# A graph-attention kernel: the opening's statistics placed ahead of the folds of the attention vectors, and the weight loads split over two queues

### What is the reference?

```python
h = jnp.maximum(_layernorm(x, axis=-1), 0.0)
h = jnp.einsum('ni,hif->hnf', h, W)
s1 = jnp.einsum('hnf,hf->hn', h, a1)
s2 = jnp.einsum('hnf,hf->hn', h, a2)
scores = jax.nn.leaky_relu(s1[:, :, None] + s2[:, None, :], negative_slope=0.2)
scores = jnp.where(adj[None] > 0, scores, NEG_BIG)
att = jax.nn.softmax(scores, axis=-1)
out = jnp.einsum('hnm,hmf->hnf', att, h)
return x + jax.nn.elu(jnp.transpose(out, (1, 0, 2)).reshape(N, 512))
```

### What was edited?

VectorE computes statistics and scale for tiles 0 and 1 first, then makes the folds, then computes the statistics of tile 2. The scratch of the folds moves from the two buffers of the normalised tiles to the two buffers that the scan uses. Half of the weight loads, and both loads of attention vectors, are issued by ScalarE at its start; SyncE issues the other half. TensorE waits for weights and folds only ahead of its first product with the weights.

```diff
--- before.py
+++ after.py
@@ -126,8 +126,8 @@
         hn_t = sb("hn_t", [P, 2, D], F32)
         row_sb = sb("row_sb", [P, 3, ROW], F32)
         s2_top = sb("s2_top", [P, H], F32)
-        left1 = sb("left1", [P, WORDS], F32)
-        left2 = sb("left2", [P, WORDS], F32)
+        left = sb("left", [P, 2, WORDS], F32)
+        left1, left2, fold_sb = left[:, 0, :], left[:, 1, :], left
         keys = sb("keys", [P, PAIR, SLOTS], F32)
         keys_i = sb("keys_i", [P, PAIR * SLOTS], I32)
         col_i = sb("col_i", [P, PAIR * SLOTS], I32)
@@ -300,12 +300,10 @@
                     sp.dma_start(x_sb[:, (r + 2) % 3, :], rows(x, t + 2)).then_inc(x_landed[(r + 2) % 3], 16)
             for t in range(2):
                 sp.dma_start(x_sb[:, t, :], rows(x, t)).then_inc(x_landed[t], 16)
-            for k in range(KT):
+            for k in range(KT // 2):
                 for half in range(2):
                     sp.dma_start(w_sb[:, k, half, 0:HALF].rearrange("p (h f) -> p h f", f=F),
                                  w_view[:, k, half]).then_inc(w_landed, 16)
-            sp.dma_start(a_sb[:, 0, :], a1.rearrange("h f -> (h f)").partition_broadcast(P)).then_inc(a1_landed, 16)
-            sp.dma_start(a_sb[:, 1, :], a2.rearrange("h f -> (h f)").partition_broadcast(P)).then_inc(a2_landed, 16)
 
             each_tile(sp, load, 0)
 
@@ -479,6 +477,13 @@
                     nc.scalar.copy(row_sb[:, to, HF:ROW], h_ps[b][:, 1, HALF:HALF + H])
                     nc.scalar.copy(row_sb[:, to, 0:HF].rearrange("p (s w) -> p s w", s=2),
                                    h_ps[b][:, :, 0:HALF]).then_inc(h_copied, 1)
+
+            act.dma_start(a_sb[:, 0, :], a1.rearrange("h f -> (h f)").partition_broadcast(P)).then_inc(a1_landed, 16)
+            act.dma_start(a_sb[:, 1, :], a2.rearrange("h f -> (h f)").partition_broadcast(P)).then_inc(a2_landed, 16)
+            for k in range(KT // 2, KT):
+                for half in range(2):
+                    act.dma_start(w_sb[:, k, half, 0:HALF].rearrange("p (h f) -> p h f", f=F),
+                                  w_view[:, k, half]).then_inc(w_landed, 16)
 
             act.wait_ge(pool_const, 17)
             act.wait_ge(var_done, 1)
@@ -566,22 +571,6 @@
             nc.vector.scalar_tensor_tensor(out=column[0:2, :], in0=high_bit[:], scalar=ident[0:2, 1:2], in1=low_bits[:],
                                            op0=ALU.mult, op1=ALU.add).then_inc(dve_const, 1)
 
-            dve.wait_ge(w_landed, 16 * 2 * KT)
-            dve.wait_ge(a1_landed, 16)
-            dve.wait_ge(a2_landed, 16)
-            done = WEIGHED + 3
-            for k in range(KT):
-                for s in range(2):
-                    scratch = hn[:, s, :]
-                    nc.vector.tensor_tensor(scratch.rearrange("p (s w) -> p s w", s=2), w_sb[:, k, :, 0:HALF],
-                                            a_sb[:, s, :].rearrange("p (s w) -> p s w", s=2),
-                                            ALU.mult).then_inc(dve_const, 1)
-                    dve.wait_ge(dve_const, done + 1)
-                    nc.vector.tensor_reduce(w_sb[:, k, s, HALF:HALF + H], scratch.rearrange("p (h f) -> p h f", h=H),
-                                            AX_X, ALU.add).then_inc(dve_const, 1)
-                    dve.wait_ge(dve_const, done + 2)
-                    done += 2
-
             def settle(n):
 
 
@@ -613,14 +602,14 @@
                 dve.sem_inc(extract_begun, 1)
                 nc.vector.max(top[:, 0:8], words[:]).then_inc(step, 1)
                 dve.wait_ge(step, 1)
-                nc.vector.match_replace(left1[:], top[:, 0:8], words[:], 0.0).then_inc(step, 1)
+                nc.vector.match_replace(left1, top[:, 0:8], words[:], 0.0).then_inc(step, 1)
                 dve.wait_ge(step, 2)
                 dve.sem_inc(words_read, 1)
-                nc.vector.max(top[:, 8:16], left1[:]).then_inc(step, 1)
+                nc.vector.max(top[:, 8:16], left1).then_inc(step, 1)
                 dve.wait_ge(step, 3)
-                nc.vector.match_replace(left2[:], top[:, 8:16], left1[:], 0.0).then_inc(step, 1)
+                nc.vector.match_replace(left2, top[:, 8:16], left1, 0.0).then_inc(step, 1)
                 dve.wait_ge(step, 4)
-                nc.vector.max(top[:, 16:24], left2[:]).then_inc(step, 1)
+                nc.vector.max(top[:, 16:24], left2).then_inc(step, 1)
                 settle(5)
 
             def decode(t0):
@@ -757,9 +746,9 @@
                     split(0, UNROLL)
                     dve.wait_ge(words_packed, T)
                     choose(0, 0, False)
-                if has(-1):
-                    scale_shift(t + 1, r + 1, has(1))
-                if has(-2):
+                if has(-1) and has(1):
+                    scale_shift(t + 1, r + 1, True)
+                if has(-2) and has(1):
                     statistics(r + 2, landed(i, r, -2, 3))
                 if has(1):
 
@@ -776,6 +765,24 @@
             statistics(0, 16)
             scale_shift(0, 0, False)
             statistics(1, 16)
+            scale_shift(1, 1, False)
+
+            dve.wait_ge(w_landed, 16 * 2 * KT)
+            dve.wait_ge(a1_landed, 16)
+            dve.wait_ge(a2_landed, 16)
+            done = WEIGHED + 3
+            for k in range(KT):
+                for s in range(2):
+                    scratch = fold_sb[:, s, :]
+                    nc.vector.tensor_tensor(scratch.rearrange("p (s w) -> p s w", s=2), w_sb[:, k, :, 0:HALF],
+                                            a_sb[:, s, :].rearrange("p (s w) -> p s w", s=2),
+                                            ALU.mult).then_inc(dve_const, 1)
+                    dve.wait_ge(dve_const, done + 1)
+                    nc.vector.tensor_reduce(w_sb[:, k, s, HALF:HALF + H], scratch.rearrange("p (h f) -> p h f", h=H),
+                                            AX_X, ALU.add).then_inc(dve_const, 1)
+                    dve.wait_ge(dve_const, done + 2)
+                    done += 2
+            statistics(2, 16)
             each_tile(dve, node_step, 1)
 
             def weigh_part(b, c0, c1):
@@ -988,6 +995,9 @@
                 if has(1):
 
                     b = (r + 1) % 2
+                    if not has(2):
+                        pe.wait_ge(w_landed, 16 * 2 * KT)
+                        pe.wait_ge(dve_const, WEIGHED + 3 + 4 * KT)
                     pe.wait_ge(hn_t_done, t)
                     if has(3):
                         pe.wait_ge(h_copied, t - 2)
@@ -1025,8 +1035,7 @@
                     last.then_inc(words_packed, 1)
 
             pe.wait_ge(pool_const, 17)
-            pe.wait_ge(w_landed, 16 * 2 * KT)
-            pe.wait_ge(dve_const, WEIGHED + 3 + 4 * KT)
+            pe.wait_ge(dve_const, WEIGHED + 3)
             each_tile(pe, node_step, 1)
 
             def expand(t, r, used):
```

### What does the profiler show before the change?

How to read it: one execution, slowest core, us unless ns; L and a number is a source line. 1 busy time by engine, 2 the same in 40 slices (tenths; PEclk the granted TensorE clock), 3 DMA queues, 4 the chain that set the end, 5 groups by cost and what they waited for, 6 DMA issues and landing times.

```text
span 1053.5 us, 18727 instructions
## 1 busy us (share of the span) xinstructions
PE 802.7 (76%) x5385; PEld 634.1 (60%) x5385; DVE 815.1 (77%) x2299; ACT 838.1 (80%) x1923; POOL 461.4 (44%) x504
## 2 busy tenths in 40 slices
PE   0677666776777677727988989888988898988796
PEld 0454444454554455426777777777777777777675
DVE  5588788888888888876677877777788777877775
ACT  0988888888888888836888878888888888887774
POOL 2000000000000000036777777777777777777770
PEclk9998888888898888867999989999999999999988
DMA  9899999999999999646788888888888888888882
GB/s 309 347 415 416 416 416 416 417 417 416 416 417 417 416 417 415 259 146 207 235 275 273 271 262 261 282 274 266 263 287 278 262 262 285 277 264 264 284 266 88
DMA packets 95972, 331.17 MB, mean 314 GB/s; under 512 B 15808, under 2 KB 15808, under 8 KB 95936
## 3 DMA queue, kind: packets, MB, share of 16 engines
q1 hardware_dynamic: 57504, 202.92, 49.6%
q0 software_dynamic: 38432, 127.83, 37.8%
HBM read 305.33 MB, written 25.36 MB: 314 GB/s over the span
## 4 chain that ended last, share of the span: by engine, by line
DMA 31%; POOL 26%; issue 21%; DVE 12%; ACT 5%; PE 3%; SPq 1%; ACTq 0%; DVEq 0%; POOLq 0%
POOL adj_sb L410 26%; DMA adj_sb<-in_adj 23%; DMA adj_sb<-node_table,index 6%; DVE adj_sb L783 4%; DMA x_sb<-in_x 2%; ACT mask L462 1%; ACT hn L451 1%; PE psum L1068 1%; PE psum L1070 1%; ACT row_sb L480 1%; ACT hn_t L467 1%; DMA a_sb<-in_L_gnn_a 1%; DVE back L741 1%; DVE hn L576 1%; DVE w_sb L580 1%
## 5 line engine op out<-in xcount | busy, mean ns | idle before, releaser
L410 POOL DMA_INDIRECT adj_sb<-node_table,index x432 | 429.4, 994 | 147.0 <-issue 135.8
L1068 PE MATMUL psum<-adj_sb,mask 128*128 128x256 f32 x864 | 271.2, 396 | 67.3 <-DVE adj_sb L783 67.3
L462 ACT ACTIVATE mask<-adj_sb 128x6144 bf16<-128x6144 int32 x48 | 255.6, 5325 | 59.8 <-DMA adj_sb<-in_adj 59.8
L498 ACT ACTIVATE adj_sb<-adj_sb 128x64 f32<-128x64 f32 x1152 | 285.2, 336 | 1.6
L1070 PE MATMUL psum<-adj_sb,mask 128*128 128x264 f32 x864 | 268.6, 393 | 0.0
L1068 PEld LDWEIGHTS psum<-adj_sb,mask 128*128 128x128 f32 x864 | 160.8, 194 | 108.9 <-DVE adj_sb L783 61.4
L996 PE MATMUL psum<-w_sb,hn_t 128*128 128x264 f32 x768 | 217.3, 444 | 0.0
L396 POOL DMA_DIRECT2D node_table<-row_sb x48 | 26.0, 543 | 418.7 <-ACT row_sb L480 418.7
L783 DVE TENSOR_TENSOR adj_sb<-adj_sb,psum 128x1024 f32<-128x1024 f32 x144 | 192.8, 1394 | 16.0 <-ACT psum L510 16.0
L996 PEld LDWEIGHTS psum<-w_sb,hn_t 128*128 128x128 f32 x768 | 165.2, 221 | 58.9 <-issue 24.8
L1070 PEld LDWEIGHTS psum<-adj_sb,mask 128*128 128x128 f32 x864 | 167.8, 194 | 24.0
(11 more groups left out here) (151 smaller groups left out, 1266.6 us busy)
## 6 DMA issues: line engine op xcount, KB each, us to landing
adj_sb<-in_adj SPq DMA_DIRECT2D x48, 3072.0 KB, 18.3
x_sb<-in_x SPq DMA_DIRECT2D x96, 256.0 KB, 5.5
node_table<-row_sb POOLq DMA_DIRECT2D x48, 260.0 KB, 6.1
adj_sb<-node_table SPq DMA_DIRECT2D x48, 256.0 KB, 4.7
out<-out_sb SPq DMA_DIRECT2D x48, 256.0 KB, 4.9
adj_sb<-node_table,index POOLq DMA_INDIRECT x432, 4.3
w_sb<-in_L_gnn_W SPq DMA_DIRECT2D x8, 128.0 KB, 3.4
a_sb<-in_L_gnn_a SPq DMA_DIRECT2D x2, 256.0 KB, 6.2
```

The source lines that it names most:

```text
L410: nc.gpsimd.indirect_dma_start(gath[r % 3][:, c, :], None, table, bass.IndirectOffsetOnAxis(index[:, r % 2, c:c + 1], 0)).then_inc(gathere ...
L462: nc.scalar.activation(mask[:, r % 2, :], adj_sb[:, r % 3, :], ACT.Relu, accum_out=adj_sum[:, bass.ds(t, 1)]).then_inc(mask_done, 1)
L498: last = nc.scalar.mul(piece, piece, gath[b][:, c, HF + head:HF + head + 1])
L1068: nc.tensor.matmul(to[:, 0, 0:HALF], one_hot, gath[b][:, c, 0:HALF], start=(c == 0), stop=(c == OWN))
```

### What were the times without the change?

| | |
|---|---|
| time, median of 3 runs | 1060.12 us (1054.3 to 1063.05) |
| the profiled execution | 1055.09 us, span 1053.5 us |
| VectorE busy | 815.1 us (77%) |
| ScalarE busy | 838.1 us (80%) |
| TensorE busy | 802.7 us (76%) |
| GpSimd busy | 461.4 us (44%) |
| HBM read and written | 305.33 MB and 25.36 MB |
| loads of adjacency tiles | 48 of 3072 KB, median 18.3 us from issue to landing |

### What was predicted before the run?

The prediction took DMA transfers to bound the node stage (416 GB/s). Closing the idle gap, 3.1 us, plus 1.0 us for the split loads gave 4.1 us, 0.4%, edge stage untouched: 1056.0 us, range 1050 to 1061.

### What happened to the run time?

Run time went down by 0.51%.

The changed kernel took 1052.52 us (median of 19 runs, 1047.49 to 1060.19) against 1057.66 us of the kernel before (19 runs, 1054.3 to 1063.62). The ratio is 0.9949, 95% interval 0.9931 to 0.9967: 0.5% less, about 5 us. (The ratios in this document are estimated from all runs; they can differ by about 0.001 from the quotient of two medians.) The profiled execution has a span of 1047.3 us.

What follows compares the result with a forecast made beforehand.

Steps and rivals of the forecast that it cites:

- a gap of 3.1 us: Opening of the node stage: DMA idle 0.60 + 1.78 + 0.68 = 3.1 us as the first two adjacency tiles run out; closes.
- that one load: Node stage opening: third adjacency tile, issued only at 30.19 us behind a load of x awaiting the first normalised tile.
- most of this lead was slack: Node stage masks: the mask comes 9 us earlier, but most of that is slack; only DMA idle time can be won.
- the second mask at 27.5 us: Node stage opening: folds from about 14.5 to 26 us, then third tile's statistics, hold it until about 27.5 us; no new gap.
- the split: Weight loads on two queues: first adjacency tile issued some 3 us earlier, only 0.8 us idle from 8 to 12; counted 0.8 to 1.3 us.
- The level: Whole kernel time after the change: 1056.0 us predicted, range 1050 to 1061.
- the 4.1 forecast: Total gain, all in the node stage: 3.1 + 1.0 = 4.1 us, 0.4%; edge stage untouched.
- The strongest way to a slower kernel: Node stage opening: late weights, folds ending beyond 33 us, second mask held, new gap of old size plus 2 us: 1062 us.

### Why was the prediction right?

Main cause: the kernel is 0.5% faster (1052.52 against 1057.66 us) because the DMA engines, which set the pace of the whole first stage, no longer run dry between 26 and 32 us. There the kernel before moved 144 to 286 GB/s in two of three 2 us stretches and 43 GB/s in the third, and the changed kernel moves 409 to 430. The smaller part of the gain comes earlier: over the first 12 us the rate is 205 GB/s instead of 183. With all stretches to 60 us counted the changed kernel has moved 2.07 MB more, 0.26 MB of it in the first 12 us, and 2.07 MB at 416 GB/s are 5.0 us; the last mask of the stage starts 4.68 us earlier. In eight profiled executions of seven kernels the bytes moved in the first 60 us told the start of the last mask within 0.6 us. Of the 4.68 us, 3.35 came with VectorE's new order alone, all loads left on SyncE's queue (0.9969 times the time of the kernel before, 0.9941 to 0.9997); the split of the loads alone, in the old order, gave 1.56 (1.0003, 0.998 to 1.0025, so that the time by itself does not show it).

- The prediction said that the third adjacency tile, issued behind a load of x that waits for the first normalised tile, would be issued near 14 us and close a gap of 3.1 us. It is issued at 13.85 us instead of 30.19, and no gap is left. The size was read from the idle share, 3.1 us; the order alone gave 3.35. The share misses the low rate at both edges of a gap: between 30 and 32 us the share was 0.66 and the rate 144 GB/s, a third of the steady rate. The three rates fall short of 416 GB/s by 130, 373 and 272, so that by missing bytes the stretches lack (130 + 373 + 272) x 2 / 416 = 3.7 us.
- The prediction put the gap down to that one load. This step was incomplete. With the third tile issued early and the statistics left late, the gap came back at 34 to 38 us, since all three buffers were full and the first mask, begun at 29.99 us, had to free one; the last mask came only 1.63 us earlier. The early statistics do two things: they let the third tile be issued in time and the first mask start in time. The first by itself gave 1.63 us, and the remaining 1.72 of the 3.35 us came only with both; the second was not run by itself. The number held because the change does both, which the prediction had not reasoned out.
- The prediction said that the masks would come 9 us earlier and that most of this lead was slack. That held: the second mask came 8.3 us earlier and the last one 4.68. With seven repeated statistics instructions put ahead of the first statistics in the changed kernel, so that these began 5.80 us later, the second mask started 4.45 us later and the last mask 0.32 us later; that kernel took 0.9969 times the time of the kernel before (0.9948 to 0.999). The slack is finite: with sixteen such instructions, and the first statistics 13.27 us later, the second mask started at 40.43 us, a gap opened at 44 to 50 us, and the kernel was no faster than before (1.0022, 0.9994 to 1.0051).
- The prediction had the second mask at 27.5 us, held by the folds and the statistics of the third tile behind them. It started at 28.50 us and was held by its tile: ScalarE had waited 1.26 us for the transfer. The folds ran from 14.32 to 25.86 us, as forecast.
- The prediction gave the split 0.8 to 1.3 us; its share is 1.3 us on top of the order (436.59 against 435.26 us) and 1.56 us alone. The reason given was wrong, so that the number was luck. The first adjacency tile was to be issued 3 us earlier; it was issued 1.0 us earlier (6.55 against 7.58 us), since SyncE needed 4.66 us for its four weight loads, as long as for eight before, and was spared only the two loads of attention vectors. The split changes the rates instead: from 8 to 12 us four executions with the split, in the new order and in the old one, moved 280 to 284 GB/s, and four without it 153 to 171, while the two stretches from 2 to 6 us fell from 269 and 246 GB/s in the kernel before to 200 and 181 in the changed one. Over the first 12 us this comes to 205 GB/s against 181 with the new order alone, which is worth 0.7 us; the first mask started 1.74 us earlier (20.28 against 22.02 us). What makes up the rest, and whether the second queue or the earlier place of the attention vectors raises the rate, is open.
- The level was 3.5 us off, 1056.0 us against 1052.52. The forecast was taken from the kernel before at 1060.12 us, the median of three runs; over 19 runs it took 1057.66 us, which is 2.5 us of the miss. The other 1.0 us is in the gain, 5.1 us against the 4.1 forecast, and lies within the interval of the ratio, some 2 us to either side.
- The Trainium skill (DMA: Bandwidth & Descriptors, section "Issuing engines are not separate DMA queues") says that issuing from several engines at once "will only save the time on the sequencer it takes to initiate the DMA". Here even that was saved only in small part: in four executions with the split, four weight loads took SyncE 3.69 to 4.68 us and ScalarE 4.22 to 4.74 us to issue, against 4.49 to 4.66 us for all eight on one queue in four executions without it.
- The strongest way to a slower kernel, weights that land late and folds that end beyond 33 us, did not happen: the folds were not held by a transfer at all, but began behind the scale and shift of the second tile, which end near 14.3 us.
- Behind the last mask the profiled executions show scatter only. From there to the end they take 610.6 to 619.4 us, with no order in the opening's favour, and two executions of the kernel before differ by 5.5 us in span with 0.3 us between their last masks.

### What carries over to other kernels?

In a stage that the DMA engines bound, price a change of the opening by the bytes that it gets moved by the time the pace is steady, not by how much earlier an engine starts: a first mask 9.8 us earlier was worth 4.7 us. Count a gap by its missing bytes at the steady rate rather than by its idle share, and before giving it to one late load, ask which load comes next and which buffer that one needs. When effects are smaller than the scatter of the whole time, find an event that ends the stage and repeats well; here, in two executions of one kernel, it repeated within 0.3 us where the whole span moved by 5.5 us.

### What did the runs show of the hardware?

- Eight weight loads of 128 KB took SyncE 4.66 us to issue in the kernel before. With four on SyncE and four on ScalarE, in the kernel after, both queues took as long for half the number: 4.66 us and 4.74 us, the longest single issue 2.64 us instead of 0.76, and from issue to landing 6.3 to 8.7 us instead of 3.2 to 4.3. The timelines of the two kernels, and then the traces by source line, in ns for the issue, of the kernel before and of the kernel after:

```profile
1.85 4.66 SPq L305 DMA_DIRECT2D w_sb<-in_L_gnn_W  x8
```

```profile
1.85 4.66 SPq L305 DMA_DIRECT2D w_sb<-in_L_gnn_W  x4
1.86 4.74 ACTq L485 DMA_DIRECT2D w_sb<-in_L_gnn_W  x4
```

```profile
L305 SPq DMA_DIRECT2D w_sb<-in_L_gnn_W x8: 428/507/760, 1.9 to 6.0; - x8
```

```profile
L485 ACTq DMA_DIRECT2D w_sb<-in_L_gnn_W x4: 456/778/2643, 1.9 to 4.0; - x4
```

- These pieces are 256 bytes in HBM. The Trainium skill (DMA: Bandwidth & Descriptors, section "Specifications") gives at least 512 bytes as what line rate needs. The trace agrees in direction: from 4 to 6 us, with little but weights in flight, the kernel before moved 246 GB/s at a share of 1.10, and from 2 to 6 us, with weights and vectors in flight, the kernel after moved 200 and 181 GB/s at a share of 0.83 and 0.98, against 416 GB/s later; the runs do not separate the piece size from the rest of the mixture.
- A stretch can be busy and slow. In the changed kernel with sixteen more statistics instructions ahead of the first statistics, the DMA engines ran short at 26 to 28 us, and in the 2 us behind that they showed a share of 0.97 at 318 GB/s. In the kernel after, the share from 8 to 12 us is 1.26 at 284 GB/s, so that among small pieces the share says little about the rate.
